# Two casts moved by one slot and a signal-only copy dropped in a fused attention layer

## The diff under test

The casts of chunks 8 and 9 stand in slots 13 and 15 instead of 12 and 14. In `split_max` the second write of `max_rows` now increments `ring_free` itself; it incremented `rows_ready` before, and a copy of 8x1 elements into `scrap` behind it incremented `ring_free`. The semaphore `rows_ready` and the tile `scrap` are gone, and the queue waits for the value that `ring_free` has once the turned item is taken.

```diff
+def turn_taken(slot, more, o):
+
+    return RING_STEP * o + turn_item(slot, more) + AHEAD_ITEMS + 1
...
-        hi_slot = (0, 1, 3, 4, 6, 8, 9, 11, 12, 14)
+        hi_slot = (0, 1, 3, 4, 6, 8, 9, 11, 13, 15)
...
-            def store_max_rows(h, half, count):
+            def store_max_rows(h, half, taken):
 
-                sp.wait_ge(rows_ready, count)
+                sp.wait_ge(ring_free, taken)
                 sp.dma_start(q_stack[h][STACK:STACK + MAXROWS, half, 0:RAW],
                              max_rows[:]).then_inc(rows_in, QUADS)
...
-                store_max_rows(0, 1, UNITS * i + 2)
+                store_max_rows(0, 1, turn_taken(TURN_SLOT, more, o))
...
                 nc.vector.scalar_tensor_tensor(out=max_rows[LO_ROWS:], in0=src[LO_ROWS:], scalar=-1.0 / MAXUNIT,
                                                in1=max_rows[LO_ROWS:], op0=ALU.mult,
-                                               op1=ALU.subtract).then_inc(rows_ready, 1)
-                nc.vector.tensor_copy(scrap[:], src[0:UNIT_SLOTS, 0:1]).then_inc(ring_free, 1)
+                                               op1=ALU.subtract).then_inc(ring_free, 1)
```

More of the change, by code:

```diff
@@ L681, in attention_block @@
         max_rows = sb("max_rows", [MAXROWS * RAW * UNIT_SLOTS, P], F16)
-        scrap = sb("scrap", [UNIT_SLOTS, 1])
         unit = sb("unit", [P, 1])
@@ L705, in attention_block @@
         repeated_ready = sem("repeated_ready")
-        rows_ready, rows_in = sem("rows_ready"), sem("rows_in")
+        rows_in = sem("rows_in")
         diag_ready = sem("diag_ready")
@@ L808, in _ @@
             builder.load(sp, 1)
-            store_max_rows(0, 0, 1)
+            store_max_rows(0, 0, turn_taken(TURN_SLOT - UNIT_SLOTS, True, 0))
             def step(i, o, more):
@@ L837, in step @@
                     load_q(0, 0, 0)
-                store_max_rows(1, 0, UNITS * i + 3)
+                store_max_rows(1, 0, turn_taken(UNIT_SLOTS + TURN_SLOT, more, o))
                 if more:
@@ L850, in step @@
                     load_v(0, i + 1)
-                store_max_rows(1, 1, UNITS * i + 4)
+                store_max_rows(1, 1, turn_taken(2 * UNIT_SLOTS + TURN_SLOT, more, o))
                 if i + 2 < STEPS:
@@ L861, in step @@
                         load_q(1, 0, x)
-                    store_max_rows(0, 0, UNITS * i + 5)
+                    store_max_rows(0, 0, turn_taken(3 * UNIT_SLOTS + TURN_SLOT, more, o))
                 if o == STEPS - 1:
```

## What the kernel has to compute

```python
def ref(x, ...):                               # x: (2, 2048, 256), 16 heads of 16
    q, k, v = proj(layernorm(x))               # with biases
    s = einsum('bhqd,bhkd->bhqk', q, k) / sqrt(16)
    t = arange(2048); dist = abs(t[:, None] - t[None, :])
    mask = einsum('hnqk,hn->hqk', dp ** dist, softmax(mix))   # two decays per head
    x = x + (softmax(s * mask) @ v) @ Wo.T + bo
    h = relu(layernorm(x) @ ternary(W1).T + b1)
    return x + h @ ternary(W2).T + b2
```

## Baseline

| | |
|---|---|
| time, median of 3 (lowest to highest) | 1858.9 us (1856.68 to 1860.06) |
| profiled execution: its own time, its span | 1855.23 us, 1853.4 us |
| granted TensorE clock, mean of the span | 0.974 |
| busy, share of the span | PE 95%, PEld 42%, DVE 85%, ACT 71%, POOL 41% |
| the window 700.00 to 794.50 us, in the attention | PE 94.28, DVE 84.98, ACT 74.04, POOL 47.30 us busy of 94.50 |

### One profiled run, no edit

One profiled execution on the slowest core, in us unless ns is written; L12 is line 12 of the kernel. 1 busy time (PEld: TensorE's weight loads), 2 busy tenths in 40 slices (PEclk: granted clock), 3 DMA queues, 4 the chain that ended last, 5 costly groups with the idle time before them and its releaser, 6 DMA issues. The chain is left out here.

```text
span 1853.4 us, 32057 instructions
## 1 busy us (share of the span) xinstructions
PE 1765.7 (95%) x11794; PEld 786.0 (42%) x11794; DVE 1576.9 (85%) x3755; ACT 1323.5 (71%) x1517; POOL 762.3 (41%) x399
## 2 busy tenths in 40 slices
PE   7849999999999999999999999999999999976998
PEld 4513444444444444444444444444444444424666
DVE  6669998999898989898989888998898889955785
ACT  3455777777777777878787878787878786662555
POOL 4005454554545463636272727271818180011110
PEclk9967999999999999999999999999999999997999
DMA  6885655546464646464646464636363634217431
GB/s 204 256 227 134 149 130 118 132 115 140 108 145 102 146 103 146 104 150 105 150 105 150 101 154 93 161 89 156 90 158 88 160 87 114 91 32 202 126 94 35
DMA packets 131529, 238.69 MB, mean 129 GB/s; under 512 B 27264, under 2 KB 64528, under 8 KB 121104
## 3 DMA queue, kind: packets, MB, share of 16 engines
q1 hardware_dynamic: 129152, 235.74, 52.6%
q10 hardware_dynamic: 2144, 0.40, 0.1%
q0 software_dynamic: 80, 0.54, 0.1%
HBM read 71.18 MB, written 40.65 MB: 60 GB/s over the span
## 5 line engine op out<-in xcount | busy, mean ns | idle before, releaser
L951 ACT ACTIVATE probs<-tile 128x1024 f32<-128x1024 f32 x1024 | 1000.0, 1023 | 309.5 <-PE tile L1116 164.2
L978 DVE TENSOR_REDUCE part_max<-ring 128x1 f32<-128x512 f32 x1536 | 964.1, 682 | 130.9 <-PE ring L1088 130.9
L1088 PE MATMUL ring<-k_stack,q_stack 96*128 96x512 f16 (+2 forms) x3072 | 715.0, 314 | 24.6 <-DMA q_stack<-lo 15.2
L1119 PE MATMUL tile<-q_stack,k_stack 98*128 98x512 f16 (+2 forms) x2560 | 585.0, 326 | 0.5 <-ACT probs L951 0.2
L1135 PE MATMUL acc<-probs,v_ones 128*32 128x512 f32 x4096 | 546.1, 605 | 0.0
L1088 PEld LDWEIGHTS ring<-k_stack,q_stack 96*128 96x128 f16 x3072 | 265.8, 99 | 530.7 <-DVE part_max L978 385.4
L888 POOL TENSOR_TENSOR diag<-diag,row_max 128x1024 f32<-128x1024 f32 x64 | 121.2, 1894 | 688.4 <-DVE row_max L991 688.4
L1119 PEld LDWEIGHTS tile<-q_stack,k_stack 98*128 98x128 f16 x2560 | 249.3, 98 | 277.1 <-ACT probs L951 8.3
L980 DVE TENSOR_REDUCE part_max<-ring 128x1 f32<-128x384 f32 x512 | 279.0, 545 | 8.3 <-PE ring L1088 8.2
L183 POOL TENSOR_TENSOR decayed<-qk,table_in 128x1024 f32<-128x1024 f32 x120 | 282.7, 2361 | 8.0
L197 POOL TENSOR_TENSOR lo<-decayed,hi 128x1024 f16<-128x1024 f32 x120 | 255.6, 2135 | 0.0
(11 more groups left out here) (142 smaller groups left out, 960.4 us busy)
## 6 DMA issues: line engine op xcount, KB each, us to landing
q_stack<-hi SPq DMA_DIRECT2D x320, 128.0 KB, 3.8
k_stack<-hi SPq DMA_DIRECT2D x128, 256.0 KB, 4.4
q_stack<-lo SPq DMA_DIRECT2D x160, 128.0 KB, 3.0
table_in<-table_scratch SPq DMA_DIRECT2D x64, 256.0 KB, 8.3
k_stack<-lo SPq DMA_DIRECT2D x64, 256.0 KB, 3.8
out_scratch<-heads_out SPq DMA_DIRECT2D x64, 256.0 KB, 3.1
v_scratch<-v_out SPq DMA_DIRECT2D x8, 1024.0 KB, 6.2
qk<-q_scratch SPq DMA_DIRECT2D x16, 512.0 KB, 5.0
```

The source lines that it names most:

```text
L951: nc.scalar.activation(probs[:, t % 4], tile[t % 2][:].rearrange("p a b -> p (a b)"), ACT.Exp, scale=1.0 / (SCALE * SCALE * HEAD_DIM ** 0. ...
L978: nc.vector.tensor_reduce(out[:, k:k + 1], ring_bank(n), AX.X, ALU.max).then_inc(ring_free, 1)
L1088: last = nc.tensor.matmul(ring[:, n % RING, col:col + width], q_stack[h][0:STACK, q // UNIT_SLOTS, level, q0:q0 + P], k_stack[h][0:STACK, ...
L1119: last = nc.tensor.matmul(out, k_stack[h][:, level, kb * P:(kb + 1) * P], q_stack[h][:, half, level, col:col + width], start=bank not in s ...
```

## Expected

TensorE was taken to set the attention's pace, VectorE close behind through the three-bank ring. Terms of 5.9 us, 0.5 to 1 us and 2 us were put at 8 us off 1858.9: 1851 us, range 1846 to 1857.

## Timing with the edit

Change in run time: -0.49%.

| | before | after |
|---|---|---|
| median (lowest to highest), runs side by side | 1855.85 us (1853.15 to 1861.92), 10 runs | 1850.83 us (1843.64 to 1853.01), 10 runs |
| ratio to before, 95% interval | | 0.9951 [0.9936, 0.9967] |
| profiled span | 1853.4 us | 1851.2 us |
| turn of the first slot 5 to the last turn, in the profiles | 172.55 to 1633.07: 1460.52 us | 180.19 to 1630.57: 1450.38 us |
| mean step of the attention | 94.33 us | 93.67 us |

The account below looks back on a forecast made before the run.

Parts of the forecast that it names:

- only waits of TensorE count: In the attention, VectorE idles in most slots, so work saved there counts only where TensorE waits for a bank.
- TensorE waits for the bank behind the copy: At the turns, the turned item's bank comes free only behind the copy, 0.15 us plus about 0.04 us to start.
- nearly the whole 0.19 us in 31 turns: In the attention's 31 turns where TensorE's wait ends on the copy, dropping it returns 31 x 0.19 = 5.9 us.
- the next maxima start behind the whole copy: At the turns, the next maxima start behind the copy too, and the fourth bank waits for them.
- the other turns give 0.5 to 1 us in all: In the other turns TensorE arrives at about the time of the release, so they give 0.5 to 1 us in all.
- a wait in front of the repeat lengthened slot 13: Chunk 8's cast idled 0.83 us in slot 12 before slot 13's repeat; moving it returns 0.2 us in 15 steps, 3 us.
- a crowded slot 13: A cast in slot 13 leaves ScalarE little room there, so 2 us is taken instead of 3 us.
- moving the cast of chunk 9 gains nothing: Chunk 9's cast gains nothing: the last rests about 1 us later, and its loads have several us to spare.
- the slower side: Slot 13's cast delays slot 14's exponentials 0.5 us a step, late loads hold up the queue: 1863 us; slower, chance 0.03.

## Afterwards

### Why the prediction was right, and which of its steps were off

Two causes make the kernel faster. The larger is the dropped 8x1 copy. Before, TensorE stood still in front of the third ring bank of every turn slot (the slot of each eight in which it turns the row maxima) until VectorE had made that copy and given the turned bank back: 0.17 us in slots 5 and 21, 0.11 us in slots 13 and 29. Now it does not wait there; in slots 5 and 21 it waits 0.06 us for the next maxima instead, so each of the four turn slots of a step is 0.11 us shorter (3.15 to 3.04 and 3.21 to 3.10 us). With the copy alone dropped the attention is 5.0 us shorter. The smaller cause is the cast that waited 0.83 us on ScalarE for GpSimd in slot 12 and held up the repeat of the maxima: moved behind the turn, it shortens slot 13 by another 0.25 us. The forecast was 8 us off, to 1851; measured were a ratio of 0.9951 [0.9936, 0.9967], which is 9.1 us, and 10.1 us less in the attention by the profiles. That the median came to 1850.8 us is in part luck: the kernel before had a median of 1855.85 us in the same series, not the 1858.9 us that the forecast started from. The forecast's terms add up to 8.4 to 8.9 us, and 8 were put down.

- That only waits of TensorE count, and that the turn slots hold the gain: right. Every plain slot kept its 2.84 or 2.97 us.
- That TensorE waits for the bank behind the copy, and gets it sooner without it: right. That this gives nearly the whole 0.19 us in 31 turns: too much. The third bank came 0.17 us sooner, and 0.06 us of that was lost again at the fourth bank. The forecast let the next maxima start behind the whole copy and so gain as much as the bank; in fact they started 0.08 us behind the start of the copy, inside its 0.15 us, and came only 0.09 us sooner without it. The 31 turns (slots 5 and 21) gave 0.11 us each, 3.4 us for 5.9.
- That the other turns give 0.5 to 1 us in all, as TensorE arrives there at about the time of the release: too little. In slots 13 and 29, whose waits the view did not list, TensorE waited 0.11 us for the release too. Slot 29 gave that in 15 steps, 1.7 us, and slot 13 as well once the cast was moved. The two errors nearly cancelled, which is luck: forecast 5.9 us and 0.5 to 1 more, measured 5.0 us with the copy alone dropped and 6.2 us on top of the moved casts (10.1 less 3.9).
- What that leaves open: with the bank released just as early, but a copy of other data left on VectorE behind it, the turn slots last 3.19 us: the maxima then start 0.47 us behind the write instead of 0.31, and TensorE waits for them 0.21 us in slots 5 and 21 and 0.09 us in slots 13 and 29. The whole gain needs both, the early release and the early start of the maxima; how much the release gives with the maxima as late as before is only estimated from the old timeline (0.06 us in slots 5 and 21, 0.11 us in the others).
- That a wait in front of the repeat lengthened slot 13: right. With the casts alone moved, slot 13 falls from 3.46 to 3.21 us; with an unwaiting cast of 1.05 us put back into slot 12 it stays at 3.10. The size was off: forecast 0.2 us a step, cut to 2 us in all for a crowded slot 13, measured 0.26 a step, 3.9 us alone and 5.1 us on top of the dropped copy. Slots 14 to 16 kept 2.97 us, so there was no crowding.
- That moving the cast of chunk 9 gains nothing: nearly. With chunk 8's alone moved a step lasts 94.11 us, with both 94.07.
- What was not foreseen: the two parts help each other. With the copy alone dropped slot 13 stays at 3.47 us, as TensorE comes earlier to a repeat that GpSimd's products time. Alone they save 5.0 and 3.9 us, together 10.1.
- That the cast in slot 13 might delay the exponentials of slot 14 and late loads hold up the queue, the slower side: it did not come. The cast in slot 13 ran without a wait, no exponential of slot 14 was late enough for TensorE, and the later loads held nothing up in the trace.

### What to carry to other kernels

A recorded wait names the event that came last, not the one that would bind next: before pricing a freed buffer by it, look at what the following item waits for, and take off what that will hold back (here 0.06 of 0.17 us). Look for short waits in the starts of the matmuls as well: the view of waits listed 31 turns, and TensorE waited in 31 more. Price a small instruction by the distance between the starts around it, with and without it, and not by its duration. A wait on a half-idle engine is dear where a small shared step stands behind it in its queue; put work that may wait behind such a step, and expect gains made upstream of a step timed by a third engine to be eaten there until that is done.

### What the runs showed of the hardware

- Three ways from VectorE's second write to the next maxima: 0.31 us with nothing between (742.85 to 743.16), 0.40 with a copy that reads the ring (738.96, 739.28, 739.36), 0.47 with one that reads the tile of ones (736.34, 736.66, 736.81). Behind the ring's copy the maxima start within it, after 0.08 us; behind the other only at its end, after 0.15.
- The Trainium skill, page "VectorE: DVE Perf Modes", section "Two Vector instructions with no wait between them", has a model for this: an instruction waits until the earlier ones have finished when an input of it starts in another group of 32 partitions than what the last reader of the same memory read, or its output in another than what was last written there. The second write works on partitions from 32 on, the copies and the maxima on those from 0. By that rule the old copy, which read the ring from partition 0, had already paid for the change of group, and the copy of ones, which did not read the ring, left it to the maxima. The traces agree in all three cases; no run here changed the partitions alone, so it stays an explanation that fits.
- The start of the attention varied by 9.3 us between the profiles of the seven kernels (the first slot 5's turn at 170.89 to 180.19 us) while nearly all steps of one profile agreed within 0.03 us. Why the part ahead of it varies was not looked into. For a change of half a per cent the steps in one profile said more than the medians.
